# One order for all attention slots, with the query projection at the slot's end and head 1's scores behind the transposes and the output projection

**Trace summary.** How to read it: one execution, slowest core, us unless ns; L and a number is a source line. 1 busy time by engine, 2 the same in 40 slices (tenths; PEclk the granted TensorE clock), 3 DMA queues, 4 the chain that set the end, 5 groups by cost and what they waited for, 6 DMA issues and landing times. The chain is left out here.

```text
span 1367.0 us, 24666 instructions
## 1 busy us (share of the span) xinstructions
PE 1237.8 (91%) x7168; PEld 1058.1 (77%) x7168; DVE 957.4 (70%) x2046; ACT 703.8 (51%) x1860; POOL 639.5 (47%) x664
## 2 busy tenths in 40 slices
PE   6789869999989999998999998999997899999995
PEld 5657747888877887877878877788886688888885
DVE  3857547666666766666667565776774699999997
ACT  3012236566546656555556554665663455555552
POOL 0500036455644655663656554565543245555552
PEclk9858879999999999999999998999998699999998
DMA  9200101110110111110111101101100211111100
GB/s 281 84 0 1 47 1 24 40 48 16 23 49 17 25 58 24 24 47 16 25 57 25 24 17 47 22 20 24 25 25 17 84 48 46 46 46 46 46 12 31
DMA packets 37039, 53.23 MB, mean 39 GB/s; under 512 B 12368, under 2 KB 21392, under 8 KB 35888
## 3 DMA queue, kind: packets, MB, share of 16 engines
q1 hardware_dynamic: 36912, 51.75, 14.0%
HBM read 50.55 MB, written 1.18 MB: 38 GB/s over the span
## 5 line engine op out<-in xcount | busy, mean ns | idle before, releaser
L1049 DVE CUSTOM_DVE_ANT_0 ps<-ps,a_mask,a_nqrs 128x128 f32<-128x128 f32 (+7 forms) x256 | 207.7, 819 | 134.6 <-PE ps L52 114.8
L918 ACT ACTIVATE a_probs<-ps,a_nbias 128x128 f32<-128x128 f32 (+7 forms) x256 | 190.8, 746 | 200.0 <-DVE a_nbias L1049 199.2
L1061 DVE TENSOR_TENSOR a_pT_l<-ps,a_pT_h 128x512 fp32r<-128x512 f32 x288 | 185.1, 684 | 57.6 <-ACT a_pT_h L928 55.9
L928 ACT ACTIVATE a_pT_h<-ps 128x512 fp32r<-128x512 f32 x288 | 156.1, 600 | 57.1 <-PE ps L1215 57.0
L50 PE MATMUL ps<-a_kT_h,a_qT_h 128*128 128x512 f32 (+3 forms) x384 | 137.4, 358 | 43.8 <-ACT a_probs L918 27.5
L1215 PE MATMUL ps<-ident,a_probs 128*128 128x128 f32 x1152 | 158.0, 279 | 5.7 <-ACT a_probs L918 5.5
L1402 POOL TENSOR_TENSOR m_act_l<-m_act_f,m_act_h 128x512 fp32r<-128x512 f32 x64 | 82.8, 1294 | 146.8 <-ACT m_act_h L1460 146.8
L1215 PEld LDWEIGHTS ps<-ident,a_probs 128*128 128x128 f32 x1152 | 136.3, 144 | 17.3 <-ACT a_probs L918 6.8
L812 POOL TENSOR_TENSOR a_oT<-a_oT,a_recip 128x512 f32<-128x512 f32 x64 | 99.6, 1557 | 95.4 <-ACT a_oT L971 75.4
L50 PEld LDWEIGHTS ps<-a_kT_h,a_qT_h 128*128 128x128 f32 x384 | 73.2, 191 | 82.2 <-ACT a_probs L918 39.4
L52 PE MATMUL ps<-a_kT_h,a_qT_l 128*128 128x512 f32 (+3 forms) x384 | 134.4, 350 | 0.0
(11 more groups left out here) (209 smaller groups left out, 3207.3 us busy)
## 6 DMA issues: line engine op xcount, KB each, us to landing
a_recip<-recip_rows SPq DMA_DIRECT2D x64, 256.0 KB, 3.6
m_raw<-in_m_w SPq DMA_DIRECT2D x32, 385.0 KB, 3.0
a_wset<-in_a_wset SPq DMA_DIRECT2D x8, 1024.0 KB, 5.3
r_xT<-in_xT SPq DMA_DIRECT2D x1, 1024.0 KB, 5.7
x_tok<-in_x SPq DMA_DIRECT2D x1, 1024.0 KB, 9.5
f_quant<-in_f_up_q SPq DMA_DIRECT2D x1, 1024.0 KB, 11.9
f_scale<-in_f_up_scale SPq DMA_DIRECT2D x2, 512.0 KB, 11.6
f_quant<-in_f_down_q SPq DMA_DIRECT2D x1, 1024.0 KB, 13.9
```

The lines of the kernel that those rows point to most:

```text
L918: act.activation(probs[:, s % 2, h, 0:L], score_bank(s, h), ACT.Exp, scale=-1.0, bias=nbias[:, s % 2, h:h + 1], accum_out=total[:, s % 2, ...
L928: act.activation(pT_h[:, u % FBUF, :], turn_bank(("p", s, kt)), ACT.Copy).then_inc(pT_hi, 1)
L1049: dve.tensor_tensor_reduce(out=score_bank(s, hh), in0=score_bank(s, hh), in1=mask[:, S - L:S], scale=nqrs[:, s % 2, hh:hh + 1], scalar=-MA ...
L1061: dve.tensor_tensor(pT_l[:, u % FBUF, :], turn_bank(("p", s, kt)), pT_h[:, u % FBUF, :].bitcast(F32), ALU.subtract).then_inc(pT_lo, 1)
```

**Timings so far.**

| what | value |
|---|---|
| median of 3 runs | 1368.79 us (1368.66 to 1369.61) |
| the profiled execution | 1368.77 us, span 1367.0 us |
| TensorE matmul busy | 1237.8 us (91%) |
| VectorE busy | 957.4 us (70%) |
| ScalarE busy | 703.8 us (51%) |
| GpSimd busy | 639.5 us (47%) |
| mean granted TensorE clock | 0.95 |

**Task.**

```python
q = (hidden_states @ Wq).reshape(b, s, NH, HD)      # NH = 32, HD = 128
k = (hidden_states @ Wk).reshape(b, s, NKV, HD)     # NKV = 4
v = (hidden_states @ Wv).reshape(b, s, NKV, HD)
q = _rms_norm(q, q_norm_w)
k = _rms_norm(k, k_norm_w)
...
q, k = _apply_rope(q, k, cos, sin)
...
scores = jnp.einsum('bhqd,bhkd->bhqk', q, k) * scaling
causal = jnp.tril(jnp.ones((s, s), bool))
scores = jnp.where(causal[None, None], scores, jnp.finfo(scores.dtype).min)
attn = jax.nn.softmax(scores.astype(jnp.float32), axis=-1).astype(q.dtype)
out = jnp.einsum('bhqk,bhkd->bhqd', attn, v)
out = jnp.transpose(out, (0, 2, 1, 3)).reshape(b, s, NH * HD)
return out @ Wo
```

**Patch.** All slots get one order on TensorE: scores of head 0, first probability transposes, output projection, scores of head 1, values, scores of head 2, key and value projection (in slots 10 to 13, before 11 to 14), values, scores of head 3, query transposes, values, query projection of slot s + 2 (before: of slot s + 1, early in the slot), values. The special first slot of a key head goes: the next head's keys are transposed in the last slot of the head before, into banks 5 and 6 instead of 0 and 2. VectorE rotates the queries first in a slot and ScalarE's squares wait for that rotation (before, the rotation waited for the squares); the add of the output stands before head 1's scale, and the key rotation before head 3's. On ScalarE the squares stand ahead of head 0's exponential, which stands ahead of the first probability copies. The keys are scaled by one instruction instead of eight.

```diff
--- before.py
+++ after.py
@@ -657,7 +657,9 @@
             if slot >= 1:
                 turns += [("p", slot - 1, kt) for kt in early(slot - 1)]
             for j in range(SET):
-                if j == (2 if tile_of(slot) >= NT // 2 else SET - 1):
+                if j == 2:
+                    if slot % STEPS == STEPS - 1:
+                        turns += [("k", slot, m) for m in range(2)]
                     turns.append(("q", slot + 1))
                 if slot >= 1:
                     turns += [("p", slot - 1, kt) for kt in arrivals(slot - 1, j)]
@@ -668,7 +670,7 @@
             if key[0] == "p":
                 banks = (1, 3, 5, 6) if tile_of(key[1]) >= NT // 2 else (5, 6)
                 return banks[key[2] % len(banks)]
-            return 5 if key[0] == "q" else 6
+            return 5 + key[2] if key[0] == "k" else 5
 
         def turn_bank(key):
             return ps[:, bank_of(key), :]
@@ -676,6 +678,8 @@
         def turn_before(key, last):
 
             for before in reversed(turns[:turns.index(key)]):
+                if last and before[0] == "k":
+                    continue
                 if bank_of(before) == bank_of(key) and exists(before[1], last):
                     return None if bank_of(key) < 4 and before[1] != key[1] else before
 
@@ -701,8 +705,8 @@
 
 
         ROT = 7
-        KV_PAIRS = dict(zip(range(11, 15), range(4)))
-        K_SCALE = 15
+        KV_PAIRS = dict(zip(range(10, 14), range(4)))
+        K_SCALE = 14
 
         def exists(s, last):
             return 0 <= s < (STEPS if last else 2 * STEPS)
@@ -896,12 +900,19 @@
 
             def slot(g, s, last=False):
                 def squares(s):
-                    act.wait_ge(q_mm, g * STEPS + s + 1)
+                    act.wait_ge(q_rope, g * STEPS + s + 1)
                     if s >= 2:
                         act.wait_ge(q_var, g * STEPS + s - 1)
                     for h in range(SET):
                         act.activation(square[:, s % 2, h, :], ps[:, 4, h * HD:(h + 1) * HD], ACT.Square,
                                        accum_out=qss[:, s % 2, h:h + 1]).then_inc(q_sq, 1)
+
+                def keys_high(head):
+                    if s > 0:
+                        act.wait_ge(score_mm, g * STEPS * SET + STEPS * SET)
+                    for m in range(2):
+                        act.wait_ge(kT_mm, 2 * head + m + 1)
+                        act.activation(kT_h[:, m * HALF:(m + 1) * HALF], ps[:, 5 + m, :], ACT.Copy).then_inc(kT_hi, 1)
 
                 def query_high(s):
                     act.wait_ge(qT_mm, g * STEPS + s + 1)
@@ -927,42 +938,37 @@
                             act.wait_ge(pv_mm, g * UNITS + u - FBUF + 1)
                         act.activation(pT_h[:, u % FBUF, :], turn_bank(("p", s, kt)), ACT.Copy).then_inc(pT_hi, 1)
 
+                if s < 0:
+                    squares(0)
+                    keys_high(0)
+                    query_high(0)
+                    return
                 scored, values = exists(s, last), exists(s - 1, last)
-                big = tile_of(s) >= NT // 2
+                if exists(s + 1, last):
+                    squares(s + 1)
+                if scored:
+                    exp(s, 0)
                 if values:
                     prob_high(s - 1, early(s - 1))
-                if s % STEPS == 0 and scored:
-                    for m in range(2):
-                        act.wait_ge(kT_mm, 2 * (g + s // STEPS) + m + 1)
-                        act.activation(kT_h[:, m * HALF:(m + 1) * HALF], ps[:, 2 * m, :], ACT.Copy).then_inc(kT_hi, 1)
-                    squares(s + 1)
-                    if values:
-                        prob_high(s - 1, arrivals(s - 1, 0))
-                    exp(s, 0)
+                if scored:
                     exp(s, 1)
-                else:
-                    if scored:
-                        exp(s, 0)
-                    if exists(s + 1, last):
-                        squares(s + 1)
-                    if scored:
-                        exp(s, 1)
-                    if values:
-                        prob_high(s - 1, arrivals(s - 1, 0))
+                if values:
+                    prob_high(s - 1, arrivals(s - 1, 0))
                 if scored:
                     exp(s, 2)
                 if values:
                     prob_high(s - 1, arrivals(s - 1, 1))
-                if exists(s + 1, last) and big:
+                if s in KV_PAIRS and not last:
+                    key_squares(g + 1, KV_PAIRS[s], 4)
+                if exists(s + 1, last) and s != STEPS - 1:
                     query_high(s + 1)
                 if scored:
                     exp(s, 3)
+                if s == STEPS - 1 and not last:
+                    keys_high(g + 1)
+                    query_high(s + 1)
                 if values:
                     prob_high(s - 1, arrivals(s - 1, 2))
-                if s in KV_PAIRS and not last:
-                    key_squares(g + 1, KV_PAIRS[s], 4)
-                if exists(s + 1, last) and not big:
-                    query_high(s + 1)
                 if values:
                     prob_high(s - 1, arrivals(s - 1, 3))
                     if s >= 2:
@@ -972,17 +978,9 @@
                 if s % STEPS == 0 and scored:
                     values_high(g + s // STEPS)
 
...
             for s in range(ROT):
                 slot(0, s)
             with act.Fori(0, NKV - 1) as g:
@@ -1010,9 +1008,8 @@
             def key_scale(head):
                 dve.wait_ge(k_sum, head * (NT // 2) + NT // 2)
                 dve.wait_ge(k_rs, head + 1)
-                for t in range(NT):
-                    dve.tensor_scalar(ksum[:, t, :], ksum[:, t, :], krs[:, t:t + 1], None, ALU.mult)\
-                       .then_inc(k_scaled, 1)
+                dve.tensor_tensor(ksum[:], ksum[:], krs[:].rearrange("p (t o) -> p t o", o=1).broadcast_to([P, NT, HD]),
+                                  ALU.mult).then_inc(k_scaled, 1)
 
             def values_low(head):
                 dve.wait_ge(v_hi, head + 1)
@@ -1020,7 +1017,7 @@
 
             def slot(g, s, last=False):
                 def rope(s):
-                    dve.wait_ge(q_sq, g * STEPS * SET + SET * s + SET)
+                    dve.wait_ge(q_mm, g * STEPS + s + 1)
                     if s >= 1:
                         dve.wait_ge(q_sum, g * STEPS + s)
                     q = ps[:, 4, :].rearrange("p (h n) -> p h n", h=SET)
@@ -1066,69 +1063,62 @@
                     t = tile_of(s)
                     dve.tensor_tensor(x_tok[:, t, :], ps[:, 4, 0:D], x_tok[:, t, :], ALU.add).then_inc(y_done, 1)
 
-                scored, values = exists(s, last), exists(s - 1, last)
-                big = tile_of(s) >= NT // 2
+                def keys_low(head):
+                    if s > 0:
+                        dve.wait_ge(score_mm, g * STEPS * SET + STEPS * SET)
+                    for m in range(2):
+                        dve.wait_ge(kT_hi, 2 * head + m + 1)
+                        dve.tensor_tensor(kT_l[:, m * HALF:(m + 1) * HALF], ps[:, 5 + m, :],
+                                          kT_h[:, m * HALF:(m + 1) * HALF].bitcast(F32), ALU.subtract)\
+                           .then_inc(kT_lo, 1)
+
                 if s < 0:
                     rope(0)
+                    key_scale(0)
+                    keys_low(0)
                     query_low(0)
                     return
-                if s % STEPS == 0 and scored:
-                    if values:
-                        prob_low(s - 1, early(s - 1))
-                    for m in range(2):
-                        dve.wait_ge(kT_hi, 2 * (g + s // STEPS) + m + 1)
-                        dve.tensor_tensor(kT_l[:, m * HALF:(m + 1) * HALF], ps[:, 2 * m, :],
-                                          kT_h[:, m * HALF:(m + 1) * HALF].bitcast(F32), ALU.subtract)\
-                           .then_inc(kT_lo, 1)
-                    if values:
-                        row_totals(s - 1)
-                        prob_low(s - 1, arrivals(s - 1, 0))
+                scored, values = exists(s, last), exists(s - 1, last)
+                if exists(s + 1, last):
                     rope(s + 1)
+                if scored:
                     scale_scores(s, 0)
+                if values:
+                    prob_low(s - 1, early(s - 1))
+                    row_totals(s - 1)
+                if s % STEPS == 1 and scored:
+                    values_low(g + s // STEPS)
+                if exists(s - 3, last):
+                    add_output(s - 3)
+                    if last and s - 3 >= STEPS - NT:
+                        dve.wait_ge(y_done, g * STEPS + s - 2)
+                        norm.dve_stats(dve, tile_of(s - 3))
+                if scored:
                     scale_scores(s, 1)
-                else:
-                    if scored:
-                        scale_scores(s, 0)
-                    if values:
-                        prob_low(s - 1, early(s - 1))
```

(100 more changed lines are left out.)

**Forecast.** The prediction took TensorE to bound the kernel in the attention stage. From 1368.8 us it took 9 for small slots and 12 for head changes and added 3 given back: 1351 us, range 1337 to 1364.

**Effect.** Slower: a run takes 4.0% more time than it did.

The changed kernel is slower: 1424.64 us (1422.54 to 1425.79, four runs) against 1369.2 us, a ratio of 1.0395 with a 95% interval of 1.037 to 1.0421. Its profiled span is 1423.3 us against 1367.0 us.

A forecast was written before the change was run, and what follows sets the result against it.

The forecast's parts named there:

- the earlier query transposes as a pure gain: Small slots: queries transposed earlier, query projection and rotation a slot ahead; waits on query halves and sums nearly go, about 9 us.
- the strongest way to a slower kernel: Squares before head 0's exponential and copies, rotation before its scale: TensorE held 0.5 us in 64 slots, 1380 us; slower 0.09.
- a gain from the clock at the head changes: At the three head changes most of the clock loss goes; at one, about 3.4 us was lost in four stretches.
- Head changes: Three changes of key head: each loses 4.2 us of waits and most clock loss, gains a wait; net 4, 12 in all.
- The new wait for the keys' low copy in bank 5: At each head change, TensorE waits for key copies in bank 5 behind head 3's exponential, put at 2.5 us.
- The give-back of 3 us: Output projection waits for next queries' rotation and squares; VectorE's key rotation goes before head 3's scale: 3 us taken back.
- Large slots: Slots with large tiles: TensorE order changes little, wait for head 1's exponential before head 3's scores stays; no term in the sum.

**Why the prediction was wrong.**

**Main cause.** In the slots that score a small tile and weigh the values of tile 7 or 6, the change transposes the next queries into PSUM bank 5 while probability tile 6 still lies there. ScalarE copies its high half out, then VectorE its low half, and only this low copy frees the bank. TensorE stands idle for it 27.7 us in 16 waits of up to 3.2 us. At four of the five longest waits (2.8 to 3.2 us) a stretch at half clock follows; at the fifth, of 2.9 us, none does. With only the bank assignment changed, so that an earlier probability tile is the last one in bank 5, the wait was gone and the changed kernel went from 1424.6 to 1391.1 us. By medians that is 33.6 of the 55 us by which the change had slowed the kernel. In the profiled executions the attention stage went from 904.5 to 864.1 us: 27.4 us less idle time, and 27.3 us less at half clock, which costs half of that, 13.7 us. Only half of these 13.7 us stood directly behind bank waits.

**The step that failed: the earlier query transposes as a pure gain.** The prediction said that in small slots they, with the query projection and rotation started a slot ahead, would save some 9 us of waits on the query halves and sums. These waits did go, from 8.3 + 5.0 to 3.8 + 0.6 us. But the prediction looked at what the queries need and never at who holds bank 5 in a small slot. The kernel's text gives it: tile 6 of eight or seven goes to the third of banks 1, 3, 5, 6. The kernel before put the output projection (12 matmuls, 1.4 us) and two value products (1.4 us) between head 3's scores and the query transposes. In slot 52 of 64 (fourth key head, values of tile 6, scores of tile 2) its last low copy ended at 898.65 us and the transposes ran at 899.92: 1.3 us to spare. The change took the 2.8 us out. With the early transposes alone, in the kernel before, the wait in that slot is 1.51 us.

**The second half, missed too: the copy got later.** In its sum the prediction judged the new place of rotation and squares only by whether they would be ready for the output projection. It named the squares ahead of the probability copies as the strongest way to a slower kernel, but as 0.5 us in each of 64 slots, with 1380 us at the end. The delay was real, but it cost its time at one place: at the copy in bank 5, in 16 slots. In slot 52 the first high copy started 0.7 us behind the first probability transpose before and 1.9 us behind it after, and the last low copy ended 9.7 us behind it before and 11.1 us after, 1.4 us later. This and the early place give the wait of 2.89 us. The old order with the early transposes took 1372.3 us (1371.5 us without them). With 1.5 us of additional ScalarE work ahead of the copies, which also makes the last low copy end at 11.1 us, it took 1375.3 us, and with both 1402.8 us (1372.5 us without either). So the two together make the loss, and neither of them alone. That the squares and the exponential ahead of the copies are what makes them late in the changed kernel is read from its trace; no run put the copies back in front of them.

**The clock: in the sum only as a gain.** The prediction counted a gain from the clock at the head changes and no loss anywhere. In the old order with the early transposes alone, with waits of up to 1.5 us in the bank, the granted clock stayed at 1.00 behind them; with late copies as well, around the wait of 2.66 us in slot 52, it was 0.85 and 0.81 in two stretches of 5 us. In the changed kernel 61.4 us of the stage ran at half clock in 16 stretches, against 33.9 us in 7 before: 13.8 us of time lost.

**Head changes: right mechanism, size off.** The new wait for the keys' low copy in bank 5 was put at 2.5 us and is 2.7 us, three times. Over the last slot of a head and the first two of the next, the time went from 44.5, 44.6 and 46.1 us to 42.0 us each: 9.3 us saved where 12 were forecast. The prediction let two waits on exponentials go there, 2.8 and 1.4 us. The first fell to 0.4 us. The second is no wait of the head change: it stands in every slot that scores tile 7, in the middle of a key head too:

```profile
302.66 0.50 PE L50 MATMUL ps<-a_kT_h,a_qT_h 128*128 128x512 f32 x1 [1.43 <-ACT a_probs L918]
```

It rose to 2.2 us instead of going.

**The give-back of 3 us was too small.** This was the term for the output projection's wait on the next queries' squares and for the key rotation ahead of head 3's scale. The waits for the squares (4.1 us) and for the rotated keys (8.0 us, where the output's add had cost 3.8) make 8.3 us.

**Large slots: put at nothing.** The prediction let the wait for head 1's exponential stand unchanged. In the slots that score tile 7 (second head on) it went from 1.4 to 2.0 and 2.2 us, and in slot 3 of a head, which scores tile 6, from 0.6 to 1.6 us; all waits on exponentials ahead of scores rose from 27.5 to 35.6 us, though 2.4 us fell away in the first slot of each new head. With head 1's scores put ahead of the output projection the changed kernel took 1403.7 us, 21 us less, but only some 4 us of this was such waits; 6.5 us were bank wait, 4.1 us waits for the squares and 3.4 us the clock. How much of the 20 us that stay with the banks changed would go by that was not tried.

**Open: the edge of the loop.** The slots run in a loop whose edge lies behind slot 6 of a key head and is passed twice. TensorE waits there, and the trace names no other engine. In the kernel before:

```profile
PE ps L50 <- issue: 5.1, 2, 2.7
```

In the changed kernel it is 10.1 us in two waits, with the banks changed 9.8 us. Around each of the two a stretch of 6.8 us runs at half clock, where the kernel before had none. Slots 6 and 7 together are 10.9 us longer than before, and 11.7 us with the banks changed, of the 18.6 us by which the stage then stays longer. So this one place is a large part of what the banks leave; beside it the four slots that weigh tiles 7 and 6 keep 19.8 us, and slot 15 gives 9.1 back. It goes with the new order: in all four kernels that have it the two waits are 9.2 to 10.7 us, in all four with the old order 5.1 to 5.8. No run isolated what makes it longer, and the prediction had no term for it.

Consistent bubbles in the engine that should be saturated can mean that SBUF or PSUM ran short, says the Trainium skill, Perfetto Trace Analysis, Optimization Strategy. By that rule this trace agrees: the gap before the query transposes came back in the same four slots of every head, and another bank took it away.

**What to carry to other kernels.**

Before moving an instruction ahead in a fixed order, list who used its output buffer last and when that buffer comes free, besides what its inputs wait for; here a turn in one PSUM bank was the only link between two unrelated operations. Check the two sides of such a hand-over together: a consumer that moves ahead and a producer that falls back cost little each while slack covers them, and add up to idle time once it is gone. Where the slack can't be kept, assign the banks anew before changing the order again.

**What was not expected of the hardware.**

In the old order with the query transposes moved ahead, sixteen waits of at most 1.5 us left the granted clock behind them at 1.00. With late probability copies as well the same sixteen waits took up to 2.7 us. Seven of the eight that were 2.5 us or longer had a stretch at the lower of the two levels (1.2 of 2.4 GHz) beginning right behind them, and none of the eight shorter ones (1.4 to 1.7 us) had. Over the stage there were 13 such stretches against 5. The waits cost 16.8 us more and the stage grew by 33.3 us (from 848.9 to 882.2), so that doubling a wait more than doubled its price.

The length of a wait alone does not settle it. In the changed kernel a wait of 2.9 us in the bank had no such stretch behind it, and two of three waits of 1.9 us on the key rotation had one.
